# Attention and mixture-of-experts layer on eight cores: the V-copy DMA issues move from one block into the Q/K loop

## What was changed

The 32 V copies are no longer issued in one stretch ahead of the Q/K loop. Two of them are issued in each of the 16 blocks, after the block's evacuation and ahead of its split job. Their order, size, engine and semaphores stay; the tokens that TensorE waits for are taken after the loop.

```diff
             lns_next = att_prep_ln(a + 1) if a + 1 < NA else None
-            W("scalar", t_vev, v_ones, last["v_pv"])
-            t_vpv = {}
-            for g in range(16):
-                for tsub in range(2):
-                    eng, sem = (("scalar", "PV") if (2 * g + tsub) % 2 == 0
-                                else ("scalar", "PV2"))
-                    t_vpv[sem] = bd.do(eng, lambda E, g=g, tsub=tsub:
-                                       E.dma_start(
...
-            t_vpv = (t_vpv["PV"], t_vpv["PV2"])
-            last["v_tok"] = t_vpv[0]
+            t_vpv = {"PV": None, "PV2": None}
+
+            def vpv_issue(gg):
+                g, tsub = gg // 2, gg % 2
+                sem = "PV" if gg % 2 == 0 else "PV2"
+                if gg == 0:
+                    W("scalar", t_vev, v_ones, last["v_pv"])
+                t_vpv[sem] = bd.do("scalar", lambda E, g=g, tsub=tsub:
+                                   E.dma_start(
...
+                                   sem, 16)
@@ in the loop over the 16 blocks @@
                 last["pmm%d" % (sl % 2)] = e2
                 t_evac_qk = e2
+                vpv_issue(2 * oc)
+                vpv_issue(2 * oc + 1)
                 if a >= 2:
                     pj = 16 * (a - 2) + oc
                     presplit(presplit_jobs[pj][0], presplit_jobs[pj][1], pj)
@@ after the loop @@
             last["oddst"] = t_shift["k"]
+            t_vpv = (t_vpv["PV"], t_vpv["PV2"])
+            last["v_tok"] = t_vpv[0]
```

More of the change, by code:

```diff
@@ L454, in build_nc @@
             lns_next = att_prep_ln(a + 1) if a + 1 < NA else None
-            W("scalar", t_vev, v_ones, last["v_pv"])
-            t_vpv = {}
-            for g in range(16):
-                for tsub in range(2):
-                    eng, sem = (("scalar", "PV") if (2 * g + tsub) % 2 == 0
-                                else ("scalar", "PV2"))
-                    t_vpv[sem] = bd.do(eng, lambda E, g=g, tsub=tsub:
-                                       E.dma_start(
[L463 to L469, removed]
-            t_vpv = (t_vpv["PV"], t_vpv["PV2"])
-            last["v_tok"] = t_vpv[0]
+            t_vpv = {"PV": None, "PV2": None}
[6 more added lines that the diff above has]
+                                   E.dma_start(
+                                       out=bass.AP(_raw(AR),
+                                                   8 * g * ARF + c_vpv + 1040 * tsub,
+                                                   [[ARF, 8], [65, 16], [1, 64]]),
+                                       in_=bass.AP(_raw(AR),
+                                                   g * 64 + c_vtok + 1024 * tsub,
+                                                   [[ARF, 128], [1, 64]])),
+                                   sem, 16)
             t_shift = {"q": None, "k": None}
```

## The program it belongs to

```python
xn = _layernorm(x)                                  # x: (2, 8192, 1024)
# attention over the 16 heads of each single token
qkv = (xn @ w_qkv.T).reshape(b, n, 3, 16, 64)
q, k, v = qkv[:, :, 0], qkv[:, :, 1], qkv[:, :, 2]
attn = softmax(einsum('bnhd,bngd->bnhg', q, k) * 64**-0.5)
o = einsum('bnhg,bngd->bnhd', attn, v)
o = swapaxes(o, 1, 2).reshape(b, n, d)
att = o @ w_proj.T + b_proj
# mixture of experts: 8 experts of width 512, two per token, and a shared one of 2,048
h = relu(einsum('th,eih->tei', xn, up_weights)) ** 2
routed = einsum('tei,ehi,te->th', h, down_weights, cw)   # cw: router weights
shared = (relu(xn @ shared_up.T) ** 2) @ shared_down.T
out = x + att + routed + shared
```

## Where the time went without the edit

| what | value |
|---|---|
| time, median of 2 runs | 4278.25 us (4271.63 to 4284.87) |
| profiled execution: its time | 4286.25 us |
| profiled execution: span of its slowest core (core 7) | 4284.7 us |
| spans of the eight cores | 4238.7 to 4284.7 us |
| TensorE matmuls, busy | 3350.2 us (78%) |
| VectorE / ScalarE, busy | 1027.8 us (24%) / 580.8 us (14%) |
| third to sixth attention pass | 227 to 230 us each, TensorE busy 137 to 144 us, granted clock 0.73 to 0.76 |
| chain that ended last, by engine | PE 66%, DMA 14%, DVE 6%, issue 5%, ACT 4%, ACTq 4% |

### Profiler output for the unedited kernel

One profiled execution on the slowest core, in us unless ns is written; L12 is line 12 of the kernel. 1 busy time (PEld: TensorE's weight loads), 2 busy tenths in 40 slices (PEclk: granted clock), 3 DMA queues, 4 the chain that ended last, 5 costly groups with the idle time before them and its releaser, 6 DMA issues.

```text
span 4284.7 us, 47261 instructions; the slowest of 8 cores (4238.7 to 4284.7 us)
## 1 busy us (share of the span) xinstructions
PE 3350.2 (78%) x16592; PEld 1825.2 (43%) x16592; DVE 1027.8 (24%) x2190; ACT 580.8 (14%) x1190; POOL 76.8 (2%) x148
## 2 busy tenths in 40 slices
PE   3567747475756666568999979999879999899998
PEld 1355535353535354443444434444434444344443
DVE  2221121222212121242222241222331222312222
ACT  1121011121202020211111011001111111110010
POOL 0000000000000000000000000000000000000000
PEclk7768776777686777768999979999889999799998
DMA  4426262635354463622222232232322222322222
GB/s 136 127 84 167 85 216 93 208 118 194 131 185 148 143 201 123 231 80 79 99 79 89 94 113 84 94 108 89 116 76 100 103 79 84 114 79 94 94 103 94
DMA packets 185940, 506.82 MB, mean 118 GB/s; under 512 B 50392, under 2 KB 66904, under 8 KB 185696
## 3 DMA queue, kind: packets, MB, share of 16 engines
q1 hardware_dynamic: 121840, 415.69, 29.4%
q0 software_dynamic: 20736, 75.51, 4.4%
q10 hardware_dynamic: 43136, 12.59, 1.7%
HBM read 411.44 MB, written 75.50 MB: 114 GB/s over the span
## 4 chain that ended last, share of the span: by engine, by line
PE 66%; DMA 14%; DVE 6%; issue 5%; ACT 4%; ACTq 4%; SPq 0%; DVEq 0%; POOL 0%; POOLq 0%
PE p L286 57%; ACTq L462 3%; PE p L571 3%; PE p L553 3%; DMA wb<-sqk 3%; DMA sdn_s<-ARB 2%; DMA ARB<-sv 2%; DMA wbig<-sproj 2%; DMA sup_s<-ARB 1%; PE p L331 1%; DVE ARB L264 1%; PE p L886 1%; ACT ARB L260 1%; DMA ssup<-ARB 1%; ACT AR L564 1%
## 5 line engine op out<-in xcount | busy, mean ns | idle before, releaser
L286 PE MATMUL p<-ARB,wb 128*128 128x512 bf16 (+1 forms) x7680 | 1504.3, 363 | 516.7 <-DMA wb<-sqk 324.0
L286 PEld LDWEIGHTS p<-ARB,wb 128*128 128x128 bf16 x7680 | 801.9, 106 | 1233.4 <-issue 649.6
L286 PE MATMUL p<-ARB,wbig 128*128 128x512 bf16 (+1 forms) x6144 | 1216.2, 361 | 89.5 <-DMA wbig<-sproj 28.7
L286 PEld LDWEIGHTS p<-ARB,wbig 128*128 128x128 bf16 x6144 | 612.1, 100 | 691.1 <-issue 129.2
L912 ACT ACTIVATE AR<-AR 128x512 f32<-128x512 f32 x128 | 80.6, 630 | 1196.3 <-DVE AR L907 1196.3
L286 PE MATMUL p<-ARB 128*128 128x512 bf16 x768 | 186.5, 398 | 56.4 <-DMA ARB<-sv 41.9
L264 DVE TENSOR_TENSOR ARB<-AR,ARB 128x1024 bf16<-128x1024 f32 x96 | 117.6, 1225 | 470.4 <-ACT ARB L260 470.2
L948 DVE TENSOR_TENSOR AR<-p,AR 128x512 f32<-128x512 f32 x128 | 88.5, 692 | 529.9 <-PE p L286 510.6
L571 PE MATMUL p<-AR 128*128 128x65 f32 x512 | 124.3, 421 | 78.2 <-ACT AR L564 78.2
L907 DVE TENSOR_SCALAR AR<-p 128x512 f32<-128x512 f32 x128 | 88.5, 691 | 353.6 <-PE p L286 353.6
L571 PEld LDWEIGHTS p<-AR 128*128 128x128 f32 x512 | 114.1, 328 | 95.1 <-issue 95.1
(11 more groups left out here) (88 smaller groups left out, 1119.8 us busy)
## 6 DMA issues: line engine op xcount, KB each, us to landing
wb<-sup_s SPq DMA_DIRECT2D x128, 512.0 KB, 4.2
wbig<-sdn_s SPq DMA_DIRECT2D x128, 512.0 KB, 3.4
wb<-sqk SPq DMA_DIRECT2D x112, 512.0 KB, 7.4
wb<-ssup SPq DMA_DIRECT2D x64, 512.0 KB, 4.0
wbig<-ssdn SPq DMA_DIRECT2D x64, 512.0 KB, 3.3
ARB<-sv SPq DMA_DIRECT2D x56, 512.0 KB, 4.1
wbig<-sproj SPq DMA_DIRECT2D x56, 512.0 KB, 4.1
AR<-wup SPq DMA_DIRECT2D x32, 512.0 KB, 6.4
```

Of the source, the lines that this page charges most:

```text
L286: E.matmul(psum_ap, wa, xa_, start=(first_flag and i == 0), stop=(stop_flag and i == 2)),
```

## On the chip

Faster: a run takes 2.0% less time than it did.

The kernel after takes 0.9804 of the time before, 95% interval 0.9788 to 0.9819, about 84 us less. Its undisturbed runs lie between 4187.03 and 4202.26 us, those of before between 4271.63 and 4284.87 us; executions in which a die was clocked lower are left out on both sides. The interval reaches to both sides of 0.98, so whether the gain is a little over or a little under 2%, the line on which the chances of the prediction turn, stays open.

A forecast was written before the change was run, and what follows sets the result against it. No engine was full; a loop through ScalarE, the DMA and TensorE was taken to bound the attention passes. 125 - 6 x 9 - 10 = 61 us, plus 15, gave 4278 - 76 = 4202 us, range 4160 to 4250.

The forecast's parts named there:

- The block leaves the path: Third to eighth passes: the 20.9 us block of V copy issues on ScalarE no longer delays them, 125 us at most.
- First and second pass, no gain: First pass: 16 x 1.3 us of issues return in series; second: no split jobs, copies overlap matmuls; nothing gained.
- Given back in the loop: Six passes with split jobs: issues cost about 7 us per pass, small copies lengthening loads maybe 2 us more.
- The key shift, 10 us: End of the Q/K loop: the key shift behind the last two copies adds 1.3 us in each of eight passes.
- A warmer TensorE, 15 us: Q/K blocks: shorter idling lets TensorE run some blocks nearer 2.8 than 5.3 us, worth perhaps 15 us.

The follow-up runs named there:

- run 16: Not a label of a run: the words are a verb and a count, the third to eighth attention passes each run 16 split jobs.

## Looking back

### Why the prediction was right

**The main cause.** The third to eighth attention passes each run 16 split jobs for the feed-forward weights, one per block of the loop that computes Q and K: SyncE loads an fp32 block, ScalarE casts it to bf16, VectorE subtracts, GpSimd stores. Issuing one V copy took ScalarE's queue about 0.65 us, and 32 of them in a row stood for 20.92 us ahead of the first split cast in the pass traced, with ScalarE idle; they make up 27.8% of the chain that ended last between 990 and 1062 us. The cast held back the subtract, the subtract held back SyncE's next split load, and behind that, in SyncE's order, stood the weight load that TensorE waited for, idle for 26.03 us. Dealt out over the 16 blocks, the issues let the first cast start 19.70 us earlier; 4.65 us come back, and each of the six passes, taken from the V evacuation to the first exponential of its attention, is 15.01 us shorter, 90.1 us in all, beside 89.4 us less in the mean span and a ratio of 0.9804 (0.9788 to 0.9819). That it is the queue's time and not the place of the traffic is shown by a kernel that kept the copies' bytes ahead of the loop but issued them with 2 DMAs instead of 32 (without the rearrangement of V): the first cast came 8.23 us behind the V evacuation instead of 27.24, ratio 0.969 (0.9657 to 0.9723).

On this the Trainium skill has two sentences. "Perfetto Trace Analysis", section "DMA Instruction — HWDGE (DVE, Sync)", says that the issuing sequencer is free for its next instruction only when the descriptors have been generated; the trace agrees: the block of 32 ends at 1021.83 us (1000.91 + 20.92) and the cast behind it starts only at 1022.15. "DMA: Bandwidth & Descriptors", section "Issuing engines are not separate DMA queues", says that the time on the sequencer to initiate a DMA "is usually small relative to the DMA itself"; no run here shows when a single 32 KB copy lands, so that ratio stays open; what cost time here was the sum of the initiations on one queue, 20.92 us of a pass.

**The block leaves the path: right, at most 125 us.** The prediction put the ceiling at 6 x 20.9 us, one block of issues for each pass with split jobs. Without any copies in those passes the first exponential came 21.3 us earlier in each, 128 us in all, ratio 0.9714 (0.9676 to 0.9751). With the issues in the loop, the first two still stand ahead of the first cast, so 19.70 us a pass was there to gain, 118 us: 7 less than the ceiling that the sum used.

**First and second pass, no gain: right.** These two passes run no split jobs, and the prediction gave them nothing. There were no gains beyond 1.7 us in either, and with the change in these two passes alone the ratio was 0.9981 (0.9958 to 1.0003). In the first pass the block did stand ahead of a cast, but ScalarE waits for each block's matmuls before it casts the next weights, so every issue put into the loop lengthens it. ScalarE's timeline at the start of the first pass, before and then after (L230 casts the weights, L462 and L463 issue the copies):

```profile
72.41 21.33 ACTq L462 DMA_DIRECT2D AR<-AR  x32
93.89 1.04 ACT L230 CAST wb<-AR 128x1024 bf16<-128x1024 f32 x1 [21.41 <-issue]
101.37 1.05 ACT L230 CAST wb<-AR 128x1024 bf16<-128x1024 f32 x1 [6.43 <-PE p L286]
```

```profile
73.22 1.04 ACT L230 CAST wb<-AR 128x1024 bf16<-128x1024 f32 x1
80.65 1.73 ACTq L463 DMA_DIRECT2D AR<-AR  x2
82.54 1.04 ACT L230 CAST wb<-AR 128x1024 bf16<-128x1024 f32 x1 [8.27 <-issue]
90.30 1.27 ACTq L463 DMA_DIRECT2D AR<-AR  x2
91.73 1.04 ACT L230 CAST wb<-AR 128x1024 bf16<-128x1024 f32 x1 [8.14 <-issue]
```

Measured from the V evacuation, which starts at 66.25 us on the one core and at 67.05 on the other, this cast comes 21.47 us earlier (27.64 against 6.17), but the step from cast to cast grows from 7.48 to 9.32 and 9.19 us. Where two issues replaced the 32 ahead of the loop and none went into it, the first pass did gain 17.6 us.

**Given back in the loop: right in kind, sized too high.** Forecast were 7 us a pass for the issues on the loop of weight load, matmuls and cast, and 2 us for the traffic; measured were 4.65 us together. With the copies cut to one row the first to last cast took 90.22 us, against 92.55 with whole copies and 87.90 before: about 2.3 us for issues and 2.3 for traffic. The 20.9 us of issues thus cost about a tenth of themselves. The estimate charged the two issues in every turn of a loop over three blocks. In the fifth pass of the kernel after, the chain that ended last has issues, 5.9 us in all, ahead of the first cast and in four turns; in its last two turns a cast waits for the store two jobs back, and the issues run during that wait. That this is the whole of the difference is not shown.

**The key shift, 10 us: wrong.** The key shift is the DMA behind the last block that puts half of K in its place, and the attention waits for it. The step said that the two last issues delay it by 1.3 us in each of the eight passes. In the six with split jobs it is 9.02 us from the last split cast to the first exponential before and 9.06 after. The shift's DMA stands on ScalarE's queue behind the last split cast, and here that cast's start is set by the store before it:

```profile
1056.33 0.62 ACTq L463 DMA_DIRECT2D AR<-AR  x1
...
1056.98 0.70 ACTq L463 DMA_DIRECT2D AR<-AR  x1
...
1059.80 1.04 ACT L260 CAST ARB<-AR 128x1024 bf16<-128x1024 f32 x1 [2.75 <-DMA sup_s<-ARB]
1059.93 0.66 ACTq L532 DMA_DIRECT2D AR<-AR  x1
```

These lines are the end of the fifth pass of the kernel after: the last two copies are issued by 1057.7, 2.1 us before the store releases the cast, so in this pass they delay nothing behind it. Of the 48 last casts (six passes, eight cores) a store released 37; 11 stood directly behind the issues, and what that cost is part of the 4.65 us. In the first two passes the first exponential comes 0.5 and 1.0 us later behind the last K evacuation than before: about 1.6 us of the 10.

**A warmer TensorE, 15 us: wrong.** The step expected shorter pauses to bring more blocks near 2.8 us. Busy time and granted clock of one pass, from V evacuation to V evacuation, before and then after (window, its length, PE, PEld, DVE, ACT, POOL busy, granted clock, DMA share, GB/s):

```profile
767.00:995.00 228.00, 140.61 (x833) 103.98 (x832) 48.59 (x101) 38.01 (x81) 8.50 (x16) 0.76 0.50 162
```

```profile
749.00:961.00 212.00, 140.15 (x832) 103.71 (x832) 47.64 (x100) 37.41 (x80) 8.50 (x16) 0.78 0.53 171
```

The pass is 16 us shorter at the same busy time, 140.15 against 140.61 us, and a granted clock of 0.78 against 0.76. One pause of 26 us is gone, but pauses of 4 to 10 us before a block stay, and behind them blocks still run slowly, as the one of 5.28 us behind 5.85 us of idling in the fifth pass. Of the 768 Q/K blocks of the six passes on eight cores, 451 took under 3 us before and 439 after; the mean was 3.53 us before and 3.55 after. The same bytes move in less time, 171 against 162 GB/s.

So 125 - 54 - 10 + 15 = 76 us was forecast, where the six passes show 118 - 28 = 90 and the ratio 84. The block's gain was forecast 7 us too high and the giveback 26 too high; the clock's 15 us were not there, and of the shift's 10 only about 1.6. The errors largely cancelled: the mechanism was right, but that the time came out within 8 us of the 4202 forecast is in part luck.

### What to carry to other kernels

A run of small DMAs issued by a compute engine is work on that engine's queue, though no busy column shows it: look for it as "issue" before the first instruction behind the run, and follow who waits for that instruction through the other queues. Dealt into a loop in which the engine has waits anyway, the issues and their traffic gave back 4.65 us a pass of the 19.70 gained; dealt into a loop where that engine is in series, as in the first pass, they come back almost in full (1.7 us gained, where two issues ahead of the loop gained 17.6). Fewer and larger DMAs may be better still: two issues with the same bytes took 4156.18 to 4180.87 us (ratio 0.969), the kernel after 4187.03 to 4202.26, but they leave out the rearrangement of V, and no run shows it done in so few issues.

### What the runs showed that was not expected

The time of an issue grows far less than its size. Issues of the V copies (times min/median/max ns, first and last start us) in the kernel after, 128 rows of 256 bytes each; in the kernel with copies of one row from the third pass on; and in the kernel with two copies of 2,048 rows per pass:

```profile
L463 ACTq DMA_DIRECT2D AR<-AR x256: 619/625/1616, 80.6 to 1697.5; - x128
```

```profile
L463 ACTq DMA_DIRECT2D AR<-AR x256: 503/597/2108, 83.9 to 1686.1; - x128
```

```profile
L460 ACTq DMA_DIRECT2D AR<-AR x16: 603/862/3515, 75.7 to 1563.1; - x16
```

The median issue takes 625 ns for 128 rows and 862 ns for 2,048, sixteen times the bytes, though single ones of these took up to 3,515 ns; the kernel in which 192 of the 256 copies had one row has a median of 597 ns. So the count of issues weighed far more than their bytes. And 32 copies' worth of traffic landing at once ahead of the loop did little harm: with it, the first to last split cast took 88.79 us, without any copies 87.97.
